# A four-layer graph network on one core: folded normalization in the last stage, halved last relation, store by tiles

## What was changed

It touches six things. The last relation of the last convolution is finished by `last_sums_dve`: its first half is added and divided, the second half of the earlier relations likewise, and the second half of this relation is scaled straight from PSUM into `x`; `fin_dve` does nothing for that layer. In the normalizations 2, 5, 7 and 10, the statistics of the first 384 features are taken by `norm_half_dve` as soon as those features are final. In the last stage the normalization and the rms become one scale per token, worked out from the variance, with the mean taken off and the gain applied in one pass, and the largest magnitude taken ahead of the scale. The rounding's two passes alternate tile by tile. The 64-wide norm works on all five tiles per instruction, and its rounding scale holds the rms too. The output is stored as ten DMAs, two for each tile, each tile behind its own last addition.

```diff
@@ -559,12 +559,19 @@
             norm_stats_dve(v, i, x_event, src)
             norm_apply_dve(v, i, tok_free, src, dst)
 
+        EARLY_HALF = (2, 5, 7, 10)
+
+        def norm_half_dve(v, l):
+            for t in range(T):
+                v.wait_ge(*agr.after((l.i, "fin", t, l.parts // 2 - 1)))
+                v.bn_stats(st[:, t, 0, :], x[:, t, 0:HD])
+
         def norm_stats_dve(v, i, x_event, src=None, eps=1e-5):
             src = x if src is None else src
             for t in range(T):
                 for e in x_event(t):
                     v.wait_ge(*e)
-                for hf in range(2):
+                for hf in range(1 if i in EARLY_HALF else 0, 2):
                     m = v.bn_stats(st[:, t, hf, :], src[:, t, hf * HD:(hf + 1) * HD])
...
             v.wait_ge(*lnv.after((i, "mv")))
+            if i == 10:
+                v.tensor_scalar(sd[:], mv[:, :, 1], 1.0 + 1e-6, 1e-11, ALU.mult, ALU.add).then_inc(*lnv.at((i, "sd")))
+                return
...
                         v.wait_ge(*bx.after((l.i, T - 1)))
+                        if l.H == 1 and (d, part) == (0, 1):
+                            norm_half_dve(v, l)
...
+        def last_sums_dve(v, l):
+            r = l.R - 1
+            for d in range(T):
+                key = ("agg", l.i, r, 0, d, 0)
+                v.wait_ge(*done.after(key))
+                v.wait_ge(*agr.after((l.i, r - 1, d, 0)))
+                ps = bank(key)
+                v.tensor_tensor(dn[:, d, 0:1], dn[:, d, 0:1], ps[0:Q, HD:HD + 1], ALU.add)
+                v.tensor_tensor(tok[:, d, 0:HD], tok[:, d, 0:HD], ps[0:Q, 0:HD], ALU.add).then_inc(*frees(key, agr, (l.i, r, d, 0)))
+            v.wait_ge(*agr.after((l.i, r, T - 1, 0)))
+            v.tensor_scalar(dn[:, :, 0:1], dn[:, :, 0:1], 1e-16, None, ALU.add).then_inc(*agv.at((l.i, "dn")))
+            v.wait_ge(*agv.after((l.i, "dn")))
+            v.reciprocal(rd[:, :, 0:1], dn[:, :, 0:1]).then_inc(*agv.at((l.i, "rdn")))
+            v.wait_ge(*agv.after((l.i, "rdn")))
+            v.wait_ge(*bx.after((l.i, T - 1)))
+            for hf in range(2):
+                c = slice(hf * HD, (hf + 1) * HD)
+                for d in range(T):
+                    if hf == 1:
+                        v.wait_ge(*agr.after((l.i, r - 1, d, 1)))
+                    v.scalar_tensor_tensor(x[:, d, c], tok[:, d, c], rd[:, d, 0:1], x[:, d, c], ALU.mult, ALU.add).then_inc(
+                        *agr.at((l.i, "part" if hf else "fin", d, 0)))
+            norm_half_dve(v, l)
+            for d in range(T):
+                key = ("agg", l.i, r, 0, d, 1)
+                v.wait_ge(*done.after(key))
+                v.wait_ge(*agr.after((l.i, "part", d, 0)))
+                v.scalar_tensor_tensor(x[:, d, HD:D], bank(key)[0:Q, 0:HD], rd[:, d, 0:1], x[:, d, HD:D], ALU.mult, ALU.add).then_inc(
+                    *frees(key, agr, (l.i, "fin", d, 1)))
+
         def fin_dve(v, l):
 
+            if l.i == 6:
+                return
...
                             agg_dve(v, l, r, tiles[n - 1][0] - 1)
+                            if l.i == 1 and tiles[n - 1][0] == 2:
+                                norm_half_dve(v, l)
...
                 if l.i == 6 and r == l.R - 1:
                     f3_quant_dve(v)
+                    last_sums_dve(v, l)
+                    continue
                 agg_dve(v, l, r, l.H - 1 if l.H > 1 else None)
...
-        junk = Wraw[0:Q, 3, :]
+        squares = Wraw[0:Q, 3, 0:T * F3].rearrange("p (t c) -> p t c", c=F3)
...
-        def f3_rms_dve(v, key, buf, width, gain, wait):
-
-
-            for e in wait:
-                v.wait_ge(*e)
-            for t in range(T):
-                if t > 0:
-                    v.wait_ge(*fv.after((key, "ss", t - 1)))
-                v.tensor_tensor_reduce(out=junk[:, 0:width], in0=buf[:, t, :], in1=buf[:, t, :], scale=1.0, scalar=0.0,
-                                       op0=ALU.mult, op1=ALU.add, accum_out=sd[:, t:t + 1]).then_inc(*fv.at((key, "ss", t)))
-            v.wait_ge(*fv.after((key, "ss", T - 1)))
-            v.tensor_scalar(sd[:], sd[:], 1.0 / width, 1e-6, ALU.mult, ALU.add).then_inc(*fv.at((key, "ms")))
-            v.wait_ge(*fa.after((key, "root")))
-            v.reciprocal(rs[:], sd[:]).then_inc(*fv.at((key, "rs")))
-            v.wait_ge(*fv.after((key, "rs")))
-            for t in range(T):
-                v.scalar_tensor_tensor(buf[:, t, :], buf[:, t, :], rs[:, t:t + 1], gain, ALU.mult, ALU.mult).then_inc(
-                    *fv.at((key, "g") if t == T - 1 else (key, "n", t)))
-            v.wait_ge(*fv.after((key, "g")))
-            v.tensor_reduce(sd[:], buf, AX.X, ALU.max, apply_absolute_value=True).then_inc(*fv.at((key, "amax")))
-            v.wait_ge(*fv.after((key, "amax")))
-            v.tensor_scalar(sd[:], sd[:], 1e-5, None, ALU.max).then_inc(*fv.at((key, "am1")))
+        def f3_scale_dve(v, key, root, am):
+            v.tensor_tensor(am, am, root, ALU.mult).then_inc(*fv.at((key, "am0")))
+            v.wait_ge(*fv.after((key, "am0")))
+            v.tensor_scalar(am, am, 1e-5, None, ALU.max).then_inc(*fv.at((key, "am1")))
             v.wait_ge(*fv.after((key, "am1")))
-            v.reciprocal(rs[:], sd[:]).then_inc(*fv.at((key, "am2")))
-            v.tensor_scalar(mt[:, :, 0], sd[:], 1.0 / 127.0, None, ALU.mult).then_inc(*fv.at((key, "back")))
+            v.reciprocal(sd[:], am).then_inc(*fv.at((key, "am2")))
+            v.tensor_scalar(mt[:, :, 0], am, 1.0 / 127.0, None, ALU.mult).then_inc(*fv.at((key, "back")))
             v.wait_ge(*fv.after((key, "back")))
-            v.tensor_scalar(rs[:], rs[:], 127.0, None, ALU.mult).then_inc(*fv.at((key, "am3")))
+            v.scalar_tensor_tensor(sd[:], sd[:], 127.0, root, ALU.mult, ALU.mult).then_inc(*fv.at((key, "am3")))
             v.wait_ge(*fv.after((key, "am3")))
-            for t in range(T):
-                v.tensor_scalar(buf[:, t, :], buf[:, t, :], rs[:, t:t + 1], MAGIC, ALU.mult, ALU.add).then_inc(*fv.at((key, "q1", t)))
-            for t in range(T):
-                v.wait_ge(*fv.after((key, "q1", t)))
-                v.tensor_scalar(buf[:, t, :], buf[:, t, :], MAGIC, 127.0, ALU.subtract, ALU.min).then_inc(*fv.at((key, "q", t)))
...
         def f3_dve(v):
-            norm_dve(v, 10, *turn_norm[10])
+            norm_stats_dve(v, 10, turn_norm[10][0])
             v.wait_ge(*bias_in.after(("f3", "g")))
-            f3_rms_dve(v, "f3", tok[:], D, bb[:], [tokr.after((10, t)) for t in range(T)])
+            for e in turn_norm[10][1]():
+                v.wait_ge(*e)
+            for t in range(T):
+                v.scalar_tensor_tensor(tok[:, t, :], x[:, t, :], mv[:, t, 0:1], bb[:], ALU.subtract, ALU.mult).then_inc(
+                    *tokr.at((10, t)))
+            v.wait_ge(*tokr.after((10, T - 1)))
+            v.tensor_reduce(deg[:], tok[:], AX.X, ALU.max, apply_absolute_value=True).then_inc(*fv.at(("f3", "amax")))
+            v.wait_ge(*lna.after(10))
+            v.reciprocal(rs[:], sd[:]).then_inc(*lnv.at((10, "rs")))
+            v.wait_ge(*lnv.after((10, "rs")))
+            v.wait_ge(*fv.after(("f3", "amax")))
+            f3_scale_dve(v, "f3", rs[:], deg[:])
+            for t in range(T + 1):
+                if t < T:
+                    v.tensor_scalar(tok[:, t, :], tok[:, t, :], sd[:, t:t + 1], MAGIC, ALU.mult, ALU.add).then_inc(*fv.at(("f3", "q1", t)))
+                if t > 0:
+                    v.wait_ge(*fv.after(("f3", "q1", t - 1)))
+                    v.tensor_scalar(tok[:, t - 1, :], tok[:, t - 1, :], MAGIC, 127.0, ALU.subtract, ALU.min).then_inc(
+                        *fv.at(("f3", "q", t - 1)))
             v.tensor_tensor(mm[:, :, 0], mt[:, :, 0], sm[0:Q, 4:5].to_broadcast([Q, T]), ALU.mult).then_inc(*fv.at(("f3", "back_in")))
             for t in range(T):
                 v.wait_ge(*fa.after(("f3", "silu", t)))
@@ -2716,7 +2759,22 @@
                 v.scalar_tensor_tensor(yy[:, t, :], bank(("f3", "h", t))[0:Q, 0:F3], mm[:, t, 0:1], gt[:, t, :], ALU.mult,
                                        ALU.mult).then_inc(*frees(("f3", "h", t), fv, ("f3", "y", t)))
             v.wait_ge(*fd.after("f3"))
-            f3_rms_dve(v, "f3o", yy, F3, f3go, [fv.after(("f3", "y", T - 1))])
...
+            v.wait_ge(*fv.after(("f3", "y", T - 1)))
+            v.tensor_tensor(squares, yy, yy, ALU.mult).then_inc(*fv.at(("f3o", "sq")))
+            v.tensor_tensor(yy, yy, f3go.unsqueeze(1).to_broadcast([Q, T, F3]), ALU.mult).then_inc(*fv.at(("f3o", "g")))
+            v.wait_ge(*fv.after(("f3o", "g")))
+            v.tensor_reduce(sd[:], squares, AX.X, ALU.add).then_inc(*fv.at(("f3o", "ss")))
+            v.wait_ge(*fv.after(("f3o", "ss")))
+            v.tensor_scalar(sd[:], sd[:], 1.0 / F3, 1e-6, ALU.mult, ALU.add).then_inc(*fv.at(("f3o", "ms")))
+            v.tensor_reduce(deg[:], yy, AX.X, ALU.max, apply_absolute_value=True).then_inc(*fv.at(("f3o", "amax")))
+            v.wait_ge(*fa.after(("f3o", "root")))
```

(21 more changed lines are left out.)

## What the kernel has to compute

```python
def _layernorm(x, axis=-1, eps=1e-05):
    m = jnp.mean(x, axis=axis, keepdims=True)
    v = jnp.var(x, axis=axis, keepdims=True)
    return (x - m) / jnp.sqrt(v + eps)
...
x = x + _L3_gnn_ref(_layernorm(x, axis=-1), edge_index, edge_type_3, ...)
x = x + _L3_ffn_ref(_layernorm(x, axis=-1)[None], L3_ffn_w_in, L3_ffn_g_in, L3_ffn_w_out, L3_ffn_g_out)[0]
...
# _L3_gnn_ref, second convolution: one head, three relations
e = jnp.exp(alpha - m[dst])
z = jax.ops.segment_sum(e, dst, num_segments=n_nodes)
a = e / (z[dst] + EPS)
...
def _L3_ffn_ref(x, w_in, g_in, w_out, g_out):
    EPS_NORM = 1e-06
    EPS_Q = 1e-05
    def rmsnorm(x, g):
        return x * jax.lax.rsqrt(jnp.mean(x * x, axis=-1, keepdims=True) + EPS_NORM) * g
    def activation_quant(x):
        scale = 127.0 / jnp.maximum(jnp.max(jnp.abs(x), axis=-1, keepdims=True), EPS_Q)
        return jnp.clip(jnp.round(x * scale), -128, 127) / scale
    def weight_quant(w):
        scale = 1.0 / jnp.maximum(jnp.mean(jnp.abs(w)), EPS_Q)
        return jnp.clip(jnp.round(w * scale), -1, 1) / scale
    def bitlinear(x, w, g):
        x_norm = rmsnorm(x, g)
        x_q = x_norm + jax.lax.stop_gradient(activation_quant(x_norm) - x_norm)
        w_q = w + jax.lax.stop_gradient(weight_quant(w) - w)
        return jnp.einsum('bsd,od->bso', x_q, w_q)
    h = bitlinear(x, w_in, g_in)          # 768 -> 128
    up, gate = jnp.split(h, 2, axis=-1)
    y = jax.nn.silu(gate) * up            # 64 wide
    return bitlinear(y, w_out, g_out)     # 64 -> 768
```

## Baseline

| what | value |
|---|---|
| time, median of 3 runs (lowest to highest) | 2049.07 us (2048.56 to 2059.98) |
| the profiled execution: time, span | 2056.76 us, 2055.0 us |
| TensorE matmul busy (PE) | 1643.5 us, 80% of the span |
| VectorE busy (DVE) | 1301.1 us, 63% |
| ScalarE busy (ACT) | 911.3 us, 44% |
| granted TensorE clock, mean, of full speed | 0.867 |
| matmuls of the last convolution (L1427, first operand form) | 104.4 us busy over 300 instructions |

### Profiler output for the unedited kernel

One profiled execution on the slowest core, in us unless ns is written; L12 is line 12 of the kernel. 1 busy time (PEld: TensorE's weight loads), 2 busy tenths in 40 slices (PEclk: granted clock), 3 DMA queues, 4 the chain that ended last, 5 costly groups with the idle time before them and its releaser, 6 DMA issues. The chain is left out here.

```text
span 2055.0 us, 26356 instructions
## 1 busy us (share of the span) xinstructions
PE 1643.5 (80%) x9324; PEld 1549.8 (75%) x9324; DVE 1301.1 (63%) x2535; ACT 911.3 (44%) x1562; POOL 387.6 (19%) x453
## 2 busy tenths in 40 slices
PE   7788668887499974999999478989879686779952
PEld 6787568787399874888888477989879686579951
DVE  6877727468843353789889644576466858443455
ACT  6677435425343331777777321323271634233311
POOL 0000022231113241111110211210222310343200
PEclk9899759789688986999999788995899888799985
DMA  3000130110200124899999501135222001121100
GB/s 88 1 16 1 41 105 1 45 29 1 69 16 30 33 64 181 275 365 381 368 365 360 166 20 35 47 114 192 72 61 61 17 31 46 47 56 47 49 1 37
DMA packets 94431, 202.14 MB, mean 98 GB/s; under 512 B 26964, under 2 KB 41482, under 8 KB 94302
## 3 DMA queue, kind: packets, MB, share of 16 engines
q1 hardware_dynamic: 86084, 181.63, 25.8%
q0 software_dynamic: 3808, 13.37, 2.9%
q10 hardware_dynamic: 4410, 5.47, 0.8%
HBM read 181.74 MB, written 18.70 MB: 98 GB/s over the span
## 5 line engine op out<-in xcount | busy, mean ns | idle before, releaser
L1411 PE MATMUL bank<-h_full,P_full 125*125 125x194 f32 x1000 | 186.8, 350 | 56.9 <-DVE P_full L1381 26.9
L1217 PE MATMUL bank<-Wh,xTh 128*125 128x384 f32 x660 | 226.3, 343 | 5.8 <-POOL Wl L959 3.9
L1411 PEld LDWEIGHTS bank<-h_full,P_full 125*125 125x125 f32 x1000 | 179.8, 203 | 63.6 <-issue 36.9
L1217 PE MATMUL bank<-Wl,xTh 128*125 128x384 f32 x660 | 223.8, 339 | 0.0
L1217 PE MATMUL bank<-Wh,xTl 128*125 128x384 f32 x660 | 223.8, 339 | 0.0
L331 PE MATMUL bank<-bc 125*125 125x313 bf16 (+1 forms) x1200 | 180.1, 313 | 40.7 <-DVE bc L376 28.4
L331 PEld LDWEIGHTS bank<-bc 125*125 125x125 bf16 x1200 | 168.1, 145 | 52.2 <-DVE bc L376 31.7
L1138 DVE CUSTOM_DVE_ANT_0 tmp<-mask,bc 125x625 f32<-125x625 bf16 x125 | 114.6, 917 | 87.6 <-POOL bc L1113 60.6
L959 POOL TENSOR_TENSOR Wl<-Wraw,Wh 128x768 fp32r<-128x768 f32 x66 | 124.3, 1904 | 216.4 <-ACT Wh L941 174.8
L1217 PEld LDWEIGHTS bank<-Wh,xTh 128*125 128x125 f32 x660 | 123.5, 187 | 8.3 <-POOL Wl L959 5.7
L1113 POOL PARTITION_BROADCAST bc<-rows x63 | 68.4, 1085 | 319.3 <-ACT rows L1085 156.1
(11 more groups left out here) (471 smaller groups left out, 4088.3 us busy)
## 6 DMA issues: line engine op xcount, KB each, us to landing
Wraw<-in_L_gnn_W_dram SPq DMA_DIRECT2D x84, 384.0 KB, 5.4
Wraw<-in_L_ffn_up_w_dram SPq DMA_DIRECT2D x42, 384.0 KB, 5.7
expert_rows_h<-in_L_ffn_up_w_dram SPq DMA_DIRECT2D x42, 384.0 KB, 5.7
Wraw<-in_L_ffn_down_w_dram SPq DMA_DIRECT2D x30, 512.0 KB, 6.4
expert_rows_h<-in_L_ffn_down_w_dram SPq DMA_DIRECT2D x30, 512.0 KB, 6.8
bc<-in_L_ffn_down_w_dram SPq DMA_DIRECT2D x22, 512.0 KB, 6.5
expert_rows_l<-in_L_ffn_down_w_dram SPq DMA_DIRECT2D x20, 512.0 KB, 6.5
expert_rows_l<-in_L_ffn_up_w_dram SPq DMA_DIRECT2D x26, 384.0 KB, 5.4
```

What stands on the lines that cost most here:

```text
L1217: m = pe.matmul(ps[0:Q, 0:HD], s_[:, k, t * Q:(t + 1) * Q], m_[:, k * D + hf * HD:k * D + (hf + 1) * HD], start=k == 0 and n == 0, stop=k ...
L1411: m = pe.matmul(banks[d][0:Q, 0:l.C + 2], prow(Pfull, s)[:, d * Q:(d + 1) * Q], hfull[0:Q, c:c + l.C + 2], start=s == 0, stop=s == T - 1)
```

## Forecast, written ahead of the run

It took the program's end as bound by a chain of almost only VectorE instructions; savings of 8 + 10.5 + 1 + 11.5 + 5 = 36 us gave 2013 us, and it predicted 2014 us, range 2005 to 2027 us.

## On the chip

The kernel now needs 1.2% less time.

The changed kernel takes 2026.98 us (median of 4 runs, 2021.80 to 2032.47) against 2049.51 us (median of 4, 2048.56 to 2059.98) for the kernel before: a ratio of 0.9879 with a 95% interval of 0.9842 to 0.9915. The profiled executions have spans of 2055.0 us before and 2027.6 us after, 27.4 us apart; both were slower than their median (2056.76 and 2029.35 us), the one before by 7 us, so the spans lie further apart than the medians, which differ by 22.5 us.

The account below looks back on a forecast made before the run.

Parts of the forecast that it names:

- the strongest way to a slower time: TensorE's clock left at 0.84 instead of 0.867 by the reordered work: its 1643.5 us grow by 53 us, time 2066 us.
- Last relation: End of the last convolution: adding, scaling and half the statistics move under 13.38 us of TensorE's products, saving about 8 us.
- Normalization and rounding: Last stage, end of statistics to first transpose: 22.9 us shrink to about 12.5 us, saving about 10.5 us.
- the 64-wide norm: Behind the last stage's normalization and rounding: fewer steps, losing about 1 us of its time.
- Store: Output at the program's end: four of five tiles sent early leave 5 us behind the last addition, saving about 11.5 us.
- slower case: Output store: if each tile needed a fifth of the old store's time, only about 5 us would be saved.
- the fourth term: Five early statistics passes (2.3 us) in each of three earlier stages, counted as 5 of 6.9 us saved.
- the doubtful one: Four-headed layer: VectorE may be needed for the softmax tiles, so only 5 of 6.9 us were counted over three stages.

## Review

### Why the prediction was right in direction and range, and 13 us too low in its likeliest time

**The main cause of the gain is the last stage, and it was sized right.** From TensorE's start on the last relation's second half to the end of the span the kernel before took 85.74 us and the changed one 54.65 us, 31.1 us less; the forecast's terms for it summed to 31 us. In two variants with this stage as the change has it (without the early statistics of the earlier stages, and with them at another place) the stretch was 53.1 and 54.5 us, while the whole spans lay up to 16 us apart; with the old stage and one early half alone it was 85.8 us.

**That the time lies inside the forecast's range is luck.** The forecast was 2014 us, with a range of 2005 to 2027 us; the median, 2026.98 us, is 0.02 us under the upper end, and two of the four runs lie above it. The clock, which the forecast named as the strongest way to a slower time (a mean of 0.84), did not fall as a whole: its mean was 0.872 in the changed kernel's profile and 0.867 in the one before.

The terms of the last stage, one by one:

- *Last relation (forecast 8 us).* Measured 8.1 us in the traces; with the old order put back alone the stretch became 62.07 us, 7.4 us longer. While TensorE multiplied the second half, VectorE had the time for ten passes and five statistics passes, as said, and still waited 1.7 us for the first bank.
- *Normalization and rounding (forecast 10.5 us, and 1 us for the 64-wide norm).* Measured 10.8 and 1.1 us, from the chains of the two kernels; no run undid this part alone. The forecast's own parts, one scaled pass, the maximum, nine small steps and three rounding passes, add up to 12.2 us and not to its 12.5; 12.11 us were measured. Against the gain stand 0.7 us between the first transpose and the gate's function, a term that the sum did not have.
- *Store (forecast 11.5 us).* Measured 11.9 us, 16.76 us down to 4.89 us, but the reason given was not the larger part, so the right size was luck. The forecast laid it to four of five tiles being sent early. With all ten stores issued behind the last tile the end took 9.15 us, so 7.6 us of the gain come from the form alone, two DMAs of 112 and 13 rows for each tile; with tiles sent early in the old form of 125 rows it took 13.8 us, a gain of 3.0 us. The forecast took its 5 us from a 128-row store of 384 KB that landed in 3.2 us; a fifth of the old store's 16.8 us, its slower case, is 3.35 us, so that row could not tell the two cases apart. In the old form the slower case held.

**The step that failed is the fourth term, 5 us for taking half of the statistics early in three earlier stages.** No gain shows: without them the kernel took 2021.32 us, against 2026.98 us with them (measured at different times; ratios to the kernel before 0.9835 and 0.9879, the intervals overlapping), and the traces show why, stage by stage.

- In the four-headed layer (normalization 2) the passes sit ahead of the last head's softmax tiles. TensorE then waits 3.46 to 3.49 us instead of 1.39 us for the banks, and behind the statistics VectorE waits 0.46 us longer for the square root, which together take back the 2.3 us saved there: 41.05 us instead of 40.59 us for the stretch with this part alone in the old kernel, whose time stayed the same (ratio 1.0002, 0.9978 to 1.0027). In two of five profiled executions with this order, the changed kernel's among them, the granted clock of the last head's products also fell after that wait, to 0.75 from 1.00, so that part of the stretch ran at the lower of the two levels, 1.2 instead of 2.4 GHz, and the products took 11.15 us instead of 8.45. The forecast named this layer as the doubtful one, but counted no loss.
- In the next two stages (normalizations 5 and 7) the early half was called behind the wait for the second half's first bank, so VectorE idled 9.44 and 10.44 us and then did the same passes as before: 8.43 us from that bank to the normalized tokens at normalization 5, where it was 8.42 us. The forecast counted nearly the full 2.3 us for each of them and did not ask which wait stands ahead of the call. Moved ahead of that wait they did gain 2.3 us at normalization 5; at normalization 7 they gained 0.2 us (8.51 against 8.70 us), as the square root waited on ScalarE behind weights.

**What is left, some 5 to 8 us, lies ahead of the last stage, and its cause in the median is open.** 2049.51 less 31.1, and 0.5 to 3.2 us for normalization 2, is 2018.9 to 2021.6 us; the median was 2026.98 us. (From the 2051.57 us that the kernel before took when it was measured again, 13 runs, 3 to 6 us would be left.) The profile shows one place where the changed kernel lost time in code that the change does not touch: in the last layer's first convolution, from TensorE's start on the second relation's products to its start on the third's, 92.2 us passed in the changed kernel's profile and 85.4 us in that of the variant with early halves in idle time, which has the same code there, and 88.3 us before the change. Lines of TensorE's, GpSimd's (POOL) and ScalarE's (ACT) timelines, of the changed kernel and then, with one of VectorE, of the variant:

```profile
1600.08 10.68 PE L1421 MATMUL bank<-h_full,P_full 125*125 125x194 f32 x50 [7.61 <-DVE P_full L1391]
...
1611.38 10.90 POOL L969 TENSOR_TENSOR Wl<-Wraw,Wh 128x768 fp32r<-128x768 f32 x2 [7.22 <-issue]
...
1630.52 0.82 ACT L1340 ACTIVATE P_low_plain<-bc,ac 125x625 f32<-125x625 f32 x1 [9.80 <-POOL bc L1123]
...
1692.24 10.68 PE L1421 MATMUL bank<-h_full,P_full 125*125 125x194 f32 x50 [7.72 <-DVE P_full L1391]
```

```profile
1593.36 11.10 PE L1421 MATMUL bank<-h_full,P_full 125*125 125x194 f32 x50 [7.61 <-DVE P_full L1391]
...
1604.55 3.71 POOL L969 TENSOR_TENSOR Wl<-Wraw,Wh 128x768 fp32r<-128x768 f32 x2 [7.11 <-issue]
...
1606.61 2.31 DVE L1375 TENSOR_TENSOR tmp<-tmp 125x625 f32<-125x625 f32 x1
...
1617.38 0.82 ACT L1340 ACTIVATE P_low_plain<-bc,ac 125x625 f32<-125x625 f32 x1 [1.87 <-POOL bc L1123]
...
1678.74 11.08 PE L1421 MATMUL bank<-h_full,P_full 125*125 125x194 f32 x50 [7.71 <-DVE P_full L1391]
```

TensorE's products take much the same in both. The difference starts with two subtractions of GpSimd, 10.90 us in the one and 3.71 us in the other: ScalarE then waits 9.80 instead of 1.87 us for GpSimd's next broadcast, VectorE in the changed kernel 7.85 us for ScalarE, and TensorE 5.17 us for VectorE. Of the eight profiled kernels two, the changed one and the one without early halves, show the pair at 10.9 us and the stretch at 92.2 and 91.5 us; six show 3.7 to 4.2 us and 85.4 to 88.3 us. In those six one VectorE pass beside the pair took 2.2 to 2.4 us instead of 0.8, and in the two none did, so it looks as if one of the two engines held up the other; that reading was not tested.

How often an execution has the long pair is open, and whether the change makes it more frequent too. Three variants with the changed kernel's code ahead of the last stage, one run each and all with the short pair, took 2024.77 (all stores issued late), 2027.47 (the last relation in the old order) and 2028.79 us (five stores of 125 rows); less what their own last stages cost over 54.65 us (4.3, 7.4 and 9.0 us) they come to about 2020 us, inside the 2018.9 to 2021.6 us above. The changed kernel's profiled run, 2029.35 us, less the 6.8 us of this stretch would be 2022.6 us.

### What to carry to other kernels

Where a chain of waits is nearly all one engine's instructions, its pieces can be summed from rows, and the sum for the last stage held within 1 us here, though by luck in the term of the store; work moved "earlier" has to be checked against the exact wait ahead of it in the engine's order, for behind the wait it gains nothing, and ahead of another engine's inputs it can cost as much as it saves. A store's rate is to be read from a row with the same number of rows: 125 rows at 115 GB/s and 112 and 13 rows at over 200 GB/s are the same data. Where single executions differ by 10 us, a change of 5 us in an early stage is read from its own stretch, not from the time.

### What the hardware showed unexpectedly

The form of a store decided more than its time of issue: one DMA of 125 rows, or five, moved 115 to 118 GB/s, the split ones 207 and 210 GB/s. Ten stores issued back to back took 5.79 us of the queue's time, 0.58 us each, and with the split form, early or late, the span ended 3.3 to 3.4 us behind the last issue, so the end follows the issues there. Two subtractions on GpSimd took 10.9 us in two profiled executions and 3.7 to 4.2 us in six, with the same instructions; a stretch that takes 85.4 us with the short pair took 92.2 us with the long one. And a wait of TensorE of about 3.5 us was followed by a lower granted clock in some executions (0.75 over the next 11.2 us) and not in others (1.00), with the same instructions.
